# A four-layer attention block: first cross attention handles P's transposes by quarters, self-attention takes its score tiles in diagonal order

## What was changed

In A0 each half of P is now handled as two quarters of 4 heads, one PSUM bank each: TensorE signals after the 4 transposes of a quarter, ScalarE copies each bank with an instruction of its own, and TensorE waits before a quarter only for the copy of the quarter that held the same bank. The products with V still wait for both quarters of a half. The other cross attentions keep whole halves. In A3 the four score matmuls of a pair of heads change order from (r0,g0), (r0,g1), (r1,g0), (r1,g1) to (r0,g0), (r1,g1), (r0,g1), (r1,g0).

```diff
-        pT_made = event("pT_made", CROSS, parts=2)
-        pT_kept = event("pT_kept", CROSS, parts=2)
+        pT_made = event("pT_made", CROSS[1:], parts=2)
+        pT_kept = event("pT_kept", CROSS[1:], parts=2)
+        quarter_made = event("quarter_made", ["A0"], parts=4)
+        quarter_kept = event("quarter_kept", ["A0"], parts=4)
...
+            def transpose_quarters(b, k):
+                pe.wait_ge(exp_made.sem(b), exp_made.count(ph, b, k))
+                for q in range(2):
+
+                    old, old_k = (b, 0) if k == 1 else (b + -1, 1)
+                    if old.exists:
+                        pe.wait_ge(quarter_kept.sem(old), quarter_kept.count(ph, old, 2 * old_k + q))
+                    for h in range(QH):
+                        head = (2 * k + q) * QH + h
+                        mm = nc.tensor.transpose(bank[4 + q][0:C, h * T:(h + 1) * T], p_s[b.par][:, head * C:(head + 1) * C], ident[:])
+                    mm.then_inc(quarter_made.sem(b), 1)
+
             def transpose_p(b, k):
+                if ph == "A0":
+                    return transpose_quarters(b, k)
...
             def attend(b, k, columns=None):
-                pe.wait_ge(pT_kept.sem(b), pT_kept.count(ph, b, k))
+                if ph == "A0":
+                    pe.wait_ge(quarter_kept.sem(b), quarter_kept.count(ph, b, 2 * k + 1))
+                else:
+                    pe.wait_ge(pT_kept.sem(b), pT_kept.count(ph, b, k))
...
+            def keep_quarters(b, k):
+                wait_earlier(act, att_made, ph, b, 1, k)
+                for q in range(2):
+                    act.wait_ge(quarter_made.sem(b), quarter_made.count(ph, b, 2 * k + q))
+                    nc.scalar.activation(pT_s[k][:, q * QH * T:(q + 1) * QH * T], bank[4 + q][0:C, :], ACT.Copy).then_inc(quarter_kept.sem(b), 1)
+
             def keep_pT(b, k):
+                if ph == "A0":
+                    return keep_quarters(b, k)
...
             def half_free(b, k):
 
-                wait_earlier(dve, pT_made, ph, b, 2, k)
+                if ph == "A0":
+                    wait_earlier(dve, quarter_made, ph, b, 2, 2 * k + 1)
+                else:
+                    wait_earlier(dve, pT_made, ph, b, 2, k)
...
                 for c in range(HC):
-                    for r in range(2):
-                        rows = slice(r * KH, (r + 1) * KH)
-                        for g in range(T // SEG):
+                    for turn in range(2):
+                        for r in range(2):
+                            rows, g = slice(r * KH, (r + 1) * KH), (r + turn) % 2
                             pair = h * HC + c
                             tok, key = pair * T + g * SEG, (2 * key_place(pair) + g) * KEYS
                             mm = nc.tensor.matmul(bank[4 + r][g * SEG:(g + 1) * SEG, c * KEYS:(c + 1) * KEYS],
```

## The program it belongs to

```python
# layer 0: cross attention, causal, 16 heads of 8
scores = jnp.einsum('bhqd,bhkd->bhqk', Q_, K_) / D_HEAD ** 0.5
scores = jnp.where(causal, scores, jnp.float32(-1000000000.0))
sim = jax.nn.softmax(scores, axis=-1)
att = jnp.einsum('bhqk,bhkd->bhqd', sim, V_)
att_h = _layer_norm(att.transpose(0, 2, 1, 3).reshape(Bq, Sq, D_MODEL) + q, ln_g, ln_b)
...
# layer 3: self-attention, 16 heads of 64, segments of 64 tokens, 32 extra keys
mask = causal & seg | (ki < P)
scores = jnp.einsum('bhid,bhjd->bhij', q, kf) * DH ** (-0.5)
scores = jnp.where(mask[None, None], scores, -1e+30)
probs = jax.nn.softmax(scores, axis=-1)
o = jnp.einsum('bhij,bhjd->bhid', probs, vf)
```

## The kernel as it stood

| | |
|---|---|
| median of 3 runs | 2439.62 us (2437.74 to 2443.67) |
| profiled execution | 2442.62 us, span 2440.8 us |
| TensorE matmul busy | 2287.5 us (94%) |
| VectorE busy | 1872.0 us (77%) |
| GpSimd busy | 1562.2 us (64%) |
| ScalarE busy | 1474.2 us (60%) |
| TensorE's share of the chain that ended last | 70% |
| GpSimd's share of that chain | 12% |

### Its profile

The page is one execution under the profiler, slowest core; times in us unless marked ns, Lnnn a source line. Parts: engine busy times, 40 slices in busy tenths (PEclk is TensorE's granted clock), DMA queues, the critical chain, the costliest instruction groups (busy, mean ns, idle before and its releaser), DMA issues.

```text
span 2440.8 us, 83677 instructions
## 1 busy us (share of the span) xinstructions
PE 2287.5 (94%) x27182; PEld 1807.3 (74%) x27182; DVE 1872.0 (77%) x4067; ACT 1474.2 (60%) x3344; POOL 1562.2 (64%) x2374
## 2 busy tenths in 40 slices
PE   7999999988888888999999979999999999999899
PEld 5777778976666666777778967777777777777688
DVE  5888882149999996777775678888888888888566
ACT  5777775548888886888885524444444444444443
POOL 2666663119999995666667766666666666666433
PEclk9999999979999998999999989999999999999999
DMA  4111112235555552222222223333333333333221
GB/s 128 43 43 43 43 45 63 71 90 167 168 167 168 167 157 47 52 50 52 52 50 58 69 72 93 94 96 97 95 94 95 94 94 94 94 94 93 61 62 54
DMA packets 443188, 211.72 MB, mean 87 GB/s; under 512 B 206672, under 2 KB 434000, under 8 KB 442960
## 3 DMA queue, kind: packets, MB, share of 16 engines
q1 hardware_dynamic: 443088, 210.43, 31.9%
HBM read 113.28 MB, written 29.88 MB: 59 GB/s over the span
## 4 chain that ended last, share of the span: by engine, by line
PE 70%; POOL 12%; issue 8%; ACT 4%; DVE 2%; SPq 1%; DMA 1%; POOLq 0%; DVEq 0%; ACTq 0%
PE bank L685 10%; PE bank L1458 9%; PE bank L1418 9%; PE bank L1149 6%; PE bank L702 5%; PE bank L1486 5%; PE bank L659 4%; PE bank L1163 4%; POOL sb_region L1008 4%; ACT sb_pT L771 3%; PE bank L1468 3%; PE bank L1444 3%; POOL sb_rstd L1025 2%; PE bank L1494 2%; POOL sb_z L1029 2%
## 5 line engine op out<-in xcount | busy, mean ns | idle before, releaser
L685 PE MATMUL bank<-sb_ident,sb_region 128*77 128x128 f32 x3072 | 413.0, 278 | 54.0 <-ACT sb_pT L771 50.7
L771 ACT ACTIVATE sb_pT<-bank 77x1024 f32<-77x1024 f32 x384 | 391.8, 1020 | 83.3 <-PE bank L685 82.5
L685 PEld LDWEIGHTS bank<-sb_ident,sb_region 128*77 128x77 f32 x3072 | 349.8, 151 | 107.7 <-issue 104.0
L1548 ACT ACTIVATE sb_l<-sb_l 128x640 f32<-128x640 f32 x128 | 94.5, 738 | 386.6 <-DVE sb_l L1596 386.6
L862 DVE TENSOR_REDUCE sb_max<-bank 128x8 f32<-128x616 f32 x256 | 203.4, 795 | 143.3 <-PE bank L667 74.5
L766 ACT ACTIVATE sb_region<-sb_region 128x616 f32<-128x616 f32 x384 | 276.6, 721 | 22.3 <-POOL sb_region L1008 20.7
L1675 POOL TENSOR_TENSOR sb_pn<-sb_l,sb_r_all 128x512 f32<-128x512 f32 x128 | 134.8, 1053 | 233.0 <-DVE sb_r_all L1606 222.0
L1418 PE MATMUL bank<-sb_region,sb_wqkv 128*128 128x128 f32 x2048 | 253.5, 277 | 6.2 <-DVE sb_region L1584 5.5
L1418 PEld LDWEIGHTS bank<-sb_region,sb_wqkv 128*128 128x128 f32 x2048 | 241.8, 194 | 8.8 <-DVE sb_region L1584 6.1
L1458 PE MATMUL bank<-sb_wvo,sb_region 128*64 128x512 f32 x1024 | 247.9, 605 | 0.0
L867 DVE TENSOR_TENSOR sb_region<-bank,sb_max 128x616 f32<-128x616 f32 x256 | 204.8, 800 | 11.7
(11 more groups left out here) (181 smaller groups left out, 5434.6 us busy)
## 6 DMA issues: line engine op xcount, KB each, us to landing
sb_region<-in_side SPq DMA_DIRECT2D x64, 616.0 KB, 3.8
sb_pT<-sb_region SPq DMA_DIRECT2D x512, 64.0 KB, 2.0
sb_kF<-sb_region SPq DMA_DIRECT2D x512, 64.0 KB, 2.1
scratch_after_A<-sb_y SPq DMA_DIRECT2D x256, 64.0 KB, 1.7
sb_fx<-scratch_after_A SPq DMA_DIRECT2D x96, 128.0 KB, 2.1
sb_mask<-in_mask SPq DMA_DIRECT2D x64, 154.0 KB, 2.3
sb_x<-scratch_after_F SPq DMA_DIRECT2D x128, 64.0 KB, 1.9
sb_ctx<-in_ctxT SPq DMA_DIRECT2D x192, 38.5 KB, 1.8
```

What stands on the lines that cost most here:

```text
L685: mm = nc.tensor.transpose(two[0:C, h * T:(h + 1) * T], p_s[b.par][:, head * C:(head + 1) * C], ident[:])
L771: nc.scalar.activation(pT_s[k][:], two[0:C, :], ACT.Copy).then_inc(pT_kept.sem(b), 1)
```

## Forecast, written ahead of the run

It took A0 as bound by TensorE's wait for ScalarE's copy, a VectorE and GpSimd loop almost as tight, and A3 by a full TensorE. 2439.6 - 8 (A0) - 4 (A3) = 2427.6; predicted 2428 us, range 2413 to 2441.

## Timing with the edit

About level: a run takes 0.49% less time than it did.

| | before | after |
|---|---|---|
| median | 2438.68 us | 2427.8 us (2424.0 to 2430.07) |
| ratio | | 0.9951 (95%: 0.993 to 0.9971) |
| profiled span | 2440.8 us | 2428.2 us |
| first and last causal score matmul of A0 | 11.1 and 367.2 us | 11.2 and 357.2 us |
| first hidden activation of F0 | 381.6 us | 369.6 us |

The kernel became 0.5% faster, 2427.8 us against a forecast of 2428. The last three rows of the table, starts of the first and last instruction of one line in the two traces, say where: F0, the phase behind A0, begins 12.0 us earlier, of which 356.1 - 346.0 = 10.1 us lie between the first and last scores of A0 and 1.9 us behind them. A3's scores span 847.3 us before and 848.0 us after, so A3 gave nothing.

A forecast was written before the change was run, and what follows sets the result against it.

The forecast's parts named there:

- a loop through VectorE and GpSimd: A0: scores' first weight load to end of next key blocks, 5.29 us without a ScalarE wait, binds almost as tightly.
- What the whole wait is worth: A0: TensorE's transposes wait 0.27 us per step for the copy, 17 us over 64 steps, the gain's upper end.
- The size of the gain: A0: key blocks wait for ScalarE in 17 of 35 steps, 0.12 us per step, so about 8 us gained.
- The release of the first bank: A0: with the copy starting after four transposes, the first bank is free before TensorE comes back to it.
- The cost of two copies: A0: two 512-column copies at about 0.59 us each instead of one of 1.02 us, some 0.16 us more per half.
- The diagonal order of the self-attention's scores: A3: reordering independent quarters wins 4 us of at best 14 us, with 3.4 of four quarters already at work.
- alternation could instead cost 13 us: A3: colliding score passes, 3.4 to 3 quarters, cost 0.1 us per half step, giving about 2448 us; chance of slower 0.08.

## Looking back

### Why the prediction was right on the time, and wrong on several of its terms

**The main cause.** The kernel became 0.5% faster because, in the first cross attention, the copy of the transposes of P (the attention probabilities) now starts after four transposes instead of eight. Before, a step was a ring of TensorE and ScalarE of 5.44 to 5.60 us, mean 5.51: eight transposes, one 1.02 us copy of both banks, eight transposes into the same banks. TensorE stood 9.4/35 = 0.27 us a step waiting for that copy. A second path hung on the same copy and was about as long: ScalarE's copy of a later sequence's keys stands behind it in ScalarE's order, GpSimd spreads those keys into blocks, and the next scores need the blocks. By quarters the copy starts 0.70 us after the first transpose instead of 1.14 us, so both paths get shorter, and a step takes 5.31 us on average. With the quarters alone, the self-attention as before, the kernel took 2429.02 us, a ratio of 0.994 to the kernel before. With the two copies held back until both quarters were transposed, and nothing else changed, it took 2443.76 us, a ratio of 1.0002, although the transposes no longer waited.

The Trainium skill, page "Perfetto Trace Analysis", section "Optimizing Scalar/DVE Operations", says: "If Scalar/Vector aren't saturated, but are causing bubbles on other engines, breaking up instructions may allow work to be completed sooner." This case agrees: ScalarE was idle 0.54 us before a copy, and with the split the transposes' wait for it, 9.4 us from 100 to 292 us, is gone.

**Why not all of TensorE's wait was gained: right, though the ring was misread.** The prediction held that a loop through VectorE and GpSimd (scores, maximum, the layer norm's statistics, root and centring, key blocks, next scores), read at 5.29 us from the kernel before, would bind next and cap the gain below 64 x 0.27 = 17 us. It did bind next: after the change the scores wait for GpSimd's key blocks in 27 of 36 steps, 8.1 us in that stretch, and the chain of waits runs through GpSimd in three steps of four, of 5.30 to 5.40 us. With the key blocks made ahead of the centring, which takes 0.80 us of GpSimd out of that loop, the changed kernel took 2416.04 us, 13 us less, and its steps were bound by TensorE at 5.11 us on average. The same edit on the kernel before gave nothing (ratio 1.0011, 1.0002 to 1.0021), so this loop bound only once the copy had been shortened. The 5.29 us itself is right by two errors that cancel. It holds a wait for ScalarE, against what the prediction said of it: those key blocks began 0.08 us after the key copy's end. And it stops at the end of the key blocks, while the next scores start 0.12 to 0.23 us later. In the changed kernel the stretch it measures takes 5.17 to 5.26 us in the steps that it binds.

**What the whole wait is worth: too small.** The prediction put it at 0.27 us a step, 17 us, as the upper end of A0's gain. The profile counts that wait from the modelled end of the matmul ahead. By starts, the transposes began 0.52 us behind that matmul's start and, where they did not wait, 0.11 us behind it, so the copy made them 0.41 us late. With the quarters and the early key blocks together a step lost 5.51 - 5.11 = 0.40 us and the kernel 2442.59 - 2416.04 = 26.6 us.

**The size of the gain: too small.** The prediction took 8 us, from the 4.3/35 = 0.12 us a step for which the key blocks waited for the key copy. A step became 0.20 us shorter, from 5.51 to 5.31 us, which is 13 us over 64 steps; the next phase began 12.0 us earlier, and the interval of the ratio, 0.993 to 0.9971, allows 7 to 17 us. The failed step is that the key blocks were held to wait for the key copy in 17 of 35 steps only. They waited in every one, 0.20 us on average by the starts in the timeline, of which the list of waits shows the longer ones. This wait was the right measure, and its reading was too small.

**The release of the first bank: not what counts.** The prediction gave as a reason that the first bank is free before TensorE comes back to it, which is so. But with TensorE waiting for both copies, and the copies still starting by quarters, the gain stayed whole (2430.29 us, ratio 0.9953). With banks released one by one and the copies starting late, it vanished: TensorE's wait at the transposes went, but it came back at the scores, 16.8/35 = 0.48 us a step for key blocks. A single wait can be seen to go and the step be as long as ever.

**The cost of two copies: too high.** Each takes 0.59 us, as forecast, but two in succession lie in 1.08 us, against 1.02 us for the one: 0.06 us more, not 0.16.

**The diagonal order of the self-attention's scores: wrong.** The prediction took 4 us, a small part of a possible 14 us, with only the argument that 3.4 of four quarters of TensorE were at work. With that order alone the kernel took 2439.44 us, a ratio of 0.9998 (0.9987 to 1.001), and the score matmuls of a half step (8 of a sequence's 16 heads) took 44.0/60 = 0.73 us in either order. The forecast that alternation could instead cost 13 us fell as well. (Its 2448 us was also added up wrongly: with 8 us won in the cross attention, 2439.6 - 8 + 13 is 2445 us.) So that the time came out at the forecast value was luck: a term too small by some 4 to 5 us met a term too large by 4 us, 8 + 4 against about 12 + 0.

### What to carry to other kernels

Where a copy from PSUM and the refill of its banks follow one another in a ring with TensorE, let the copy start on the first bank that is full; what paid here is the early start and all that stands behind the copy in its engine's order, not the early release. To size such a gain, read the length of the present ring and of the next longest one from the timeline, over a whole cycle of steps and from start to start, and take the difference. A list of waits can leave out short ones: an instruction that begins the same small time after another engine's in every step has waited for it. And when the gain is had, look at the ring that binds now: moving one GpSimd instruction, worth nothing before, was worth 13 us after.

### What the runs showed of the hardware

The order in which sixteen fp32 matmuls go to the four 64x64 quarters of TensorE did not matter: neighbours on the same rows or on alternating rows, 0.73 us for 32 passes either way. The Trainium skill, page "TensorE: Matmul & The Clock Gate", section "Part 3: Packing small matmuls — row/col tiling", says that a weight load overlaps matmuls in flight only when its row group differs. By that the diagonal order, with neighbours on different rows, should have overlapped more; these runs show no such difference for 64x64 quarters with 81 columns, and the measurement decides.

Two ScalarE copies of 512 columns from PSUM, one behind the other, took 1.08 us together and 0.589 us each in the records, so they overlap by 2 x 0.589 - 1.08 = 0.10 us. The Trainium skill, page "ScalarE: Activation LUTs", section "What ACT_TABLE_LOAD costs", gives 93 ns for the overlap of ACTIVATEs back to back, and the trace agrees.
